# Graph attention and isomorphism layers on one core: x2 loaded ahead of chunk 1's adjacency, a halved last chunk, and six operand products on GpSimd

### What is the reference?

```python
def _L0_gnn_ref(h, adj, W, a):          # H = 4, FH = 32
    hp = (h @ W).reshape(n, H, FH)
    s = jnp.einsum('nhf,hf->hn', hp, a_src)
    d = jnp.einsum('nhf,hf->hn', hp, a_dst)
    e = jax.nn.leaky_relu(s[:, :, None] + d[:, None, :], ALPHA)
    e = jnp.where(adj[None, :, :] > 0, e, -jnp.inf)
    attn = jax.nn.softmax(e, axis=2)
    out = jnp.einsum('hij,jhf->ihf', attn, hp).reshape(n, H * FH)
    return jax.nn.elu(out)

def _cxin_conv(x, a, eps, W, b):        # L = 3
    ax = a @ x
    h = ax + (1.0 + eps[0]) * ax
    for i in range(L):
        h = jax.nn.relu(h @ W[i].T + b[i])
    return h

def _L1_gnn_ref(x1, x2, G1, G2, eps1, eps2, W1, b1, W2, b2, Wm, bm):
    out1 = _cxin_conv(x1, G1, eps1, W1, b1)
    out2 = _cxin_conv(x2, G2, eps2, W2, b2)
    merged = jnp.concatenate((out1, out2), axis=1)
    return merged @ Wm.T + bm

x = _layernorm(x + _L0_gnn_ref(x, adj, L0_gnn_W, L0_gnn_a), axis=-1)
x = _layernorm(x + _L1_gnn_ref(x, L1_gnn_x2, adj, adj, ...), axis=-1)
```

### What was edited?

GpSimd makes the products of blocks 2 to 7; the issue of chunk 1's adjacency waits until x2 has landed. In the second stage the layers of a chunk stand at other places in the next gathers. The last chunk's x2 branch (its transposes, its three layers) is done within the last gather, and its y branch goes in two halves of 256 columns: ScalarE takes one half's layers, VectorE the other's, and merge, norm and store are by halves, the second half's store issued by ScalarE. The loop over chunks ends one pair earlier on ScalarE and VectorE to make room for it.

```diff
+        def product(eng, j):
+
+            q = j % 2
+            if j >= PARTS:
+                eng.wait_ge(second_ready, j + 1 - PARTS)
+            eng.tensor_copy(part[j % PARTS][:, :, FH], vz_den[:, q, operand_tiles(j), :].rearrange(
+                "p t h -> p (t h)")).then_inc(den_cols, 1)
+            eng.tensor_tensor(part[j % PARTS][:, :, 0:FH],
+                              xw[:, operand_tiles(j), :].rearrange("p t (h f) -> p (t h) f", h=H),
+                              vz[:, q, operand_tiles(j), :].rearrange("p t h -> p (t h)").unsqueeze(2)
+                              .to_broadcast([P, GROUP * H, FH]), ALU.mult).then_inc(part_ready, 1)
...
         @block.gpsimd
...
             pool.partition_all_reduce(topall[:], top[:], P, RMAX).then_inc(topall_ready, 1)
+            pool.wait_ge(part_ready, 2)
+            for j in (2, 3, 4):
+                product(pool, j)
             pool.wait_ge(s_first_sums, 1)
+            pool.wait_ge(x2_landed, 16 * NB)
             load_chunk(1)
+            product(pool, 5)
             pool.wait_ge(x2_top, 1)
             pool.partition_all_reduce(x2top[:, 1:2], x2top[:, 0:1], P, RMAX).then_inc(x2_topall, 1)
...
+            for j in (6, 7):
+                product(pool, j)
             pool.wait_ge(x2_second, 1)
             load_chunk(2)
...
         @block.tensor
...
-            gather(2, 0, gin_masks[2], (ring_landed, 16), layers(0) + layers(1), 1)
-            gather(3, 1, gin_masks[3], (ring_landed, 32), layers(2), 2)
-            for p in range(4, NC):
-                gather(p, p % 2, gin_masks[p % 2], (mask_landed[p % 2], (p // 2 - 1) * 16), layers(p - 1), 2)
-            for step in layers(NC - 1):
-                step()
+            gather(2, 0, gin_masks[2], (ring_landed, 16),
+                   dict(zip((0, 1, 2, 3, 5, 6, 7), layers(0) + layers(1)[:L])))
+            gather(3, 1, gin_masks[3], (ring_landed, 32),
+                   dict(zip((0, 2, 4, 6, 7), layers(1)[L:] + layers(2))))
+            for p in range(4, NC - 1):
+                gather(p, p % 2, gin_masks[p % 2], (mask_landed[p % 2], (p // 2 - 1) * 16),
+                       dict(zip((1, 3, 5, 7), layers(p - 1))))
+
+            def last_x2_layer(l):
+                pe.wait_ge(last_x2_hid, l + 1)
+                pe.matmul(ps[:, 7, :], wt[:, L + l, :], hid[:, 6 + l % 2, :],
+                          start=True, stop=True).then_inc(last_x2_mlp, 1)
+
+            def last_layer(l):
+                for half in range(2):
+                    pe.wait_ge(last_hid[half], l + 1)
+                    pe.matmul(ps[:, 4 + half, 0:CH // 2], wt[:, l, :], hid[:, 4 + l % 2, last_cols[half]],
+                              start=True, stop=True).then_inc(last_mlp[half], 1)
...
+            rest = layers(NC - 2)
+            between = [rest[0], None, rest[1], lambda: last_x2_layer(0), rest[2], rest[3],
+                       lambda: last_x2_layer(1), lambda: last_x2_layer(2)]
...
+            for c in range(NC):
+                mm = add_neighbours(c, 1, gin_masks[1])
+                if c == NC - 1:
+                    mm.then_inc(last_gathered, 1)
+                if c == 1:
+                    turn_x2_sums(NC - 1, 1).then_inc(last_x2_turned, 1)
+                else:
+                    between[c]()
+            last_layer(0)
+            pe.wait_ge(last_x2_hid, L + 1)
+            for half in range(2):
+                last_merge(half, 1)
+            last_layer(1)
+            last_layer(2)
+            for half in range(2):
+                pe.wait_ge(last_hid[half], L + 1)
+                last_merge(half, 0).then_inc(last_merged[half], 1)
...
         @block.scalar
...
+            act.wait_ge(gin_done, NC - 1)
+            hidden(0)
+            hidden(1)
+            layer(0)
+            act.wait_ge(last_x2_turned, 1)
+            act.activation(hid[:, 6, :], ps[:, 3, :], ACT.Copy, scale=gain[:, 1:2]).then_inc(last_x2_hid, 1)
+            layer(1)
+            last_x2_layer(0)
+            layer(2)
+            act.wait_ge(o_var, NC - 1)
+            act.activation(std[:, 0:K], moments[:, :, 1], ACT.Sqrt, bias=ln_eps[:, 0:1]).then_inc(o_std, 1)
+            last_x2_layer(1)
+            last_x2_layer(2)
+            act.wait_ge(last_gathered, 1)
+            for half in range(2):
+                act.activation(hid[:, 4, last_cols[half]], ps[:, 2, last_cols[half]], ACT.Copy,
+                               scale=gain[:, 0:1]).then_inc(last_hid[half], 1)
+            for l in range(L):
+                act.wait_ge(last_mlp[0], l + 1)
+                act.activation(hid[:, 4 + (l + 1) % 2, last_cols[0]], ps[:, 4, 0:CH // 2], ACT.Relu,
+                               bias=bias[:, l:l + 1]).then_inc(last_hid[0], 1)
...
         @block.vector
...
             def open_stage():
 
-                product(0)
-                product(1)
+                product(dve, 0)
+                product(dve, 1)
...
             def feed_first_chunk(c):
 
-                if c == 0:
-                    for j in (2, 3, 4):
-                        product(j)
                 if c == 2:
                     second_parts(2)
                     x2_maximum()
-                    product(5)
                     second_parts(3)
                 if c == 3:
                     second_parts(4)
                     x2_scales()
                 if c == 4:
-                    product(6)
                     x2_rest()
-                    product(7)
                     second_parts(5)
...
+            for l in range(L):
+                dve.wait_ge(last_mlp[1], l + 1)
+                dve.tensor_scalar(hid[:, 4 + (l + 1) % 2, last_cols[1]], ps[:, 5, 0:CH // 2],
+                                  bias[:, l:l + 1], 0.0, ALU.add, ALU.max).then_inc(last_hid[1], 1)
```

More of the change, by code:

```diff
@@ L244, in gat_gin_resnorm_kernel @@
         o_ready = sem("o_ready")
+        last_x2_turned = sem("last_x2_turned")
+        last_x2_hid = sem("last_x2_hid")
+        last_x2_mlp = sem("last_x2_mlp")
+        last_gathered = sem("last_gathered")
+        last_hid = [sem(f"last_hid{half}") for half in range(2)]
+        last_mlp = [sem(f"last_mlp{half}") for half in range(2)]
+        last_merged = [sem(f"last_merged{half}") for half in range(2)]
+        last_var = [sem(f"last_var{half}") for half in range(2)]
+        last_std = [sem(f"last_std{half}") for half in range(2)]
+        last_o_ready = [sem(f"last_o_ready{half}") for half in range(2)]
+        last_stored = sem("last_stored")
         passed = sem("passed")
@@ L279, in gin_chunks @@
                 step(p, NC - KEPT + p, p)
-            with eng.Fori(0, (NC - KEPT) // 2) as i:
+            with eng.Fori(0, (NC - KEPT) // 2 - 1) as i:
                 step(i * 2 + 2, i * 2, 0)
                 step(i * 2 + 3, i * 2 + 1, 1)
+        last_c = NC - KEPT - 1
+        last_cols = [slice(half * CH // 2, (half + 1) * CH // 2) for half in range(2)]
+        last_k = [slice(half * K // 2, (half + 1) * K // 2) for half in range(2)]
         full = sums[:, :, 0:H * HB].rearrange("p t (h q g) -> p t h q g", h=H, q=4)
@@ L441, in _ @@
                 store(p - 3, p - 3 - KEPT)
-            with sp.Fori(5, NC) as p:
-                store(p, p - KEPT)
+            store(5, 5 - KEPT)
+            store(6, 6 - KEPT)
+            sp.wait_ge(last_o_ready[0], 1)
+            for b in range(NB):
+                sp.dma_start(out_v[last_c, b][:, 0:K // 2 * F],
+                             res[b * Q:(b + 1) * Q, 2, last_k[0], :].rearrange("p k f -> p (k f)")
+                             ).then_inc(out_stored, 16)
             sp.wait_ge(out_stored, NC * 16 * NB)
+            sp.wait_ge(last_stored, 16 * NB)
         @block.gpsimd
@@ L648, in add_neighbours @@
                     for q in range(2):
-                        pe.matmul(ps[:, 2 * par, :], ypart[:, c, q, k, :], masks[:, c, :, k],
-                                  start=(c == 0 and k == 0 and q == 0),
-                                  stop=(c == NC - 1 and k == K - 1 and q == 1))
+                        mm = pe.matmul(ps[:, 2 * par, :], ypart[:, c, q, k, :], masks[:, c, :, k],
+                                       start=(c == 0 and k == 0 and q == 0),
+                                       stop=(c == NC - 1 and k == K - 1 and q == 1))
+                return mm
             def turn_x2_sums(p, par):
@@ L657, in turn_x2_sums, with gather @@
                     mm = pe.transpose(ps[:, 2 * par + 1, k * P:(k + 1) * P], x2s[:, par, k, :], ident[:])
-                mm.then_inc(gin_done, 1)
-            def gather(p, par, masks, landed, work, every):
+                return mm
+            def gather(p, par, masks, landed, between):
                 wait_apart(pe, [landed,
@@ L666, in gather @@
                     add_neighbours(c, par, masks)
-                    if work and c % every == every - 1:
-                        work.pop(0)()
-                turn_x2_sums(p, par)
+                    if c in between:
+                        between[c]()
```

(83 more changed lines are left out.)

### Where does the old version spend its time?

How to read it: one execution, slowest core, us unless ns; L and a number is a source line. 1 busy time by engine, 2 the same in 40 slices (tenths; PEclk the granted TensorE clock), 3 DMA queues, 4 the chain that set the end, 5 groups by cost and what they waited for, 6 DMA issues and landing times.

```text
span 726.5 us, 17008 instructions
## 1 busy us (share of the span) xinstructions
PE 673.9 (93%) x7153; PEld 554.3 (76%) x7153; DVE 527.1 (73%) x876; ACT 523.6 (72%) x742; POOL 225.2 (31%) x237
## 2 busy tenths in 40 slices
PE   4444999999999999999999999999999999999985
PEld 4344998998999999999999999999974544455442
DVE  3898989999999999899899799898974020111112
ACT  2797999999989989998999999898522232322312
POOL 4500504558535519408435053251320000000000
PEclk9867999999999999999999999999999999999998
DMA  8999599509609807904921000000042113444001
GB/s 175 105 178 228 49 156 164 57 16 218 75 2 216 90 2 198 109 2 163 113 32 60 2 17 2 2 31 1 2 157 105 30 40 120 145 144 145 12 4 29
DMA packets 33062, 61.67 MB, mean 85 GB/s; under 512 B 4576, under 2 KB 26464, under 8 KB 30560
## 3 DMA queue, kind: packets, MB, share of 16 engines
q0 software_dynamic: 18432, 16.79, 24.9%
q1 hardware_dynamic: 14560, 43.85, 17.9%
HBM read 94.11 MB, written 16.84 MB: 153 GB/s over the span
## 4 chain that ended last, share of the span: by engine, by line
PE 73%; ACT 14%; DMA 6%; issue 3%; DVE 2%; POOL 1%; SPq 0%; DVEq 0%; ACTq 0%
PE ps L604 26%; PE ps L614 23%; PE ps L649 16%; ACT ring L719 13%; PE ps L631 6%; DMA mask<-in_L_gnn_x_dram 3%; DMA mask<-in_adj_dram 2%; PE ps L639 2%; POOL mask L459 1%; DMA xs<-in_x_dram 1%; PE ps L657 0%; ACT parts L726 0%; DVE stats L1168 0%; DVE parts L937 0%; DVE ring L1035 0%
## 5 line engine op out<-in xcount | busy, mean ns | idle before, releaser
L719 ACT ACTIVATE ring<-s_all,dbig 128x512 fp8e4<-128x512 f32 x589 | 431.1, 855 | 24.4 <-PE ps L604 24.4
L604 PE MATMUL ps<-parts,ring 128*128 128x132 f16 x4096 | 415.9, 223 | 29.5 <-DVE ring L1035 28.0
L614 PE MATMUL ps<-parts,maskT 128*128 128x260 f16 (+1 forms) x2048 | 387.7, 271 | 0.0
L604 PEld LDWEIGHTS ps<-parts,ring 128*128 128x128 fp8e4 x4096 | 324.2, 98 | 55.5 <-issue 30.4
L1053 DVE TENSOR_SCALAR ring<-s_all,dneg 128x512 uint8<-128x512 f32 x435 | 227.9, 618 | 18.3 <-PE ps L604 18.2
L614 PEld LDWEIGHTS ps<-parts,maskT 128*128 128x128 fp8e4 x2048 | 162.5, 98 | 0.0
L1035 DVE TENSOR_TENSOR ring<-ring,maskT 128x2048 int32<-128x2048 int32 x64 | 150.9, 2359 | 2.5 <-ACT ring L719 2.5
L1164 DVE TENSOR_TENSOR sums<-ps,xs 128x512 f32<-128x512 f32 x8 | 5.5, 692 | 134.8 <-PE ps L639 134.8
L459 POOL DMA_DIRECT2D mask<-in_adj_dram x128 | 78.4, 632 | 44.2 <-ACT uw L767 17.6
L649 PE MATMUL ps<-maskT,mask 128*128 128x512 fp8e4 x384 | 89.7, 387 | 0.0
L837 ACT ACTIVATE s_all<-ps,bias 128x512 f32<-128x512 f32 x48 | 33.0, 687 | 62.4 <-PE ps L631 62.4
(11 more groups left out here) (112 smaller groups left out, 350.3 us busy)
## 6 DMA issues: line engine op xcount, KB each, us to landing
mask<-in_adj_dram POOLq DMA_DIRECT2D x128, 128.0 KB, 13.5
mask_words<-maskT SPq DMA_DIRECT2D x6, 2048.0 KB, 7.9
maskT<-mask_words SPq DMA_DIRECT2D x4, 2048.0 KB, 9.5
s_all<-s_rows SPq DMA_DIRECT2D x7, 1024.0 KB, 9.4
ring<-mask_words SPq DMA_DIRECT2D x2, 2048.0 KB, 11.0
xs<-in_x_dram SPq DMA_DIRECT2D x8, 256.0 KB, 7.1
mask<-in_L_gnn_x_dram SPq DMA_DIRECT2D x4, 512.0 KB, 13.6
x_sums<-sums SPq DMA_DIRECT2D x8, 256.0 KB, 9.7
```

The source lines that it names most:

```text
L604: mm = pe.matmul(ps[:, bank, at:at + HB], ringf8[:, c % RING, h, cols, k], head_parts[:, c * K + k, h], start=(c == 0 and k == 0 and (h == ...
L614: mm = pe.matmul(ps[:, 2 * t + 1, HB:HB + width], maskTf8[:, par, c, cols, k], z_x2_part[:, c * K + k, r, 0:width], start=False, stop=done ...
L719: return act.activation(ringf8[:, c % RING, h, :, k], s_all[:, par, h, :], ACT.Relu, bias=dbig[:, c * K + k, h:h + 1], scale=STEP_GAIN, sa ...
```

### What were the times without the change?

| | |
|---|---|
| Median of 3 runs | 726.85 us (726.8 to 728.07) |
| Profiled execution, its own time | 728.49 us |
| Profiled execution, span | 726.5 us |
| TensorE matmul busy | 673.9 us (93%) |
| VectorE busy | 527.1 us (73%) |
| ScalarE busy | 523.6 us (72%) |
| GpSimd busy | 225.2 us (31%) |
| Chain that ended last | PE 73%, ACT 14%, DMA 6%, issue 3% |

### What was predicted before the run?

Bounds: ScalarE's lost time in the opening, TensorE's wait for hidden rows in the middle, late rows and layer latency at the end. 4.6 + 1.3 + 4.0 = 9.9 us, less 0.6 for hand-offs: 717.6 us, range 713.5 to 721.5.

### Did it help?

New time over old: 0.9941, so faster.

The kernel took 722.68 us in the median (722.4 to 724.31, 4 runs) against 727.19 us before on the same chip: a ratio of 0.9941, 95% interval 0.9923 to 0.9959. It is faster by 4.5 us (0.6%) instead of the forecast 9.3, and lies above the range (713.5 to 721.5).

What follows compares the result with a forecast made beforehand.

Steps and rivals of the forecast that it cites:

- The opening: First of three places: x2 landing earlier lets ScalarE make the scaled copy of x2 sooner; gain of 4.6 us.
- ScalarE's idle time in the opening is what the end can gain, not TensorE's: Opening: waits stay on ScalarE's comparisons until about 170 us, so its 4.77 us idle counts, not TensorE's 9.45.
- x2 alone on the queues lands near 47 us: Opening: x2, issued at 37.6 us without chunk 1's adjacency traffic, lands near 47 us instead of 57.92.
- GpSimd's products, its adjacency issues and the all-reduce end by about 62 us, before ScalarE asks: Opening: GpSimd's work, with 16 issues of about 0.55 us, ends by about 62 us; ScalarE asks at 65.9.
- VectorE loses six products of 1.22 us each and is the earlier for it: Opening: without six products on VectorE, TensorE starts its first group about 4 us earlier, which was counted as slack.
- The strongest way to the other side: Opening: GpSimd needs 5 us or more per product, ScalarE idles 12 us instead of 4.77; time 729 us.
- Middle, 1.3 us: At 583.64 us: a gather block before the layer removes TensorE's 1.38 us wait for hidden rows; gain 1.3 us.
- End, 4.0 us: Last chunk: x2 matmuls moved, 2 us wait removed, layer latency halved; gather done 707.5, end 722.5; gain 4.0 us.

### Why was the prediction half right?

**The main cause.** The forecast was 9.3 us of gain and 4.5 came. All that came is from the second stage. The opening, of which 4.6 us were expected, gave nothing, because its two parts cancel: x2 loaded ahead of chunk 1's adjacency brings a gain, and six products moved to GpSimd take it back, by making both GpSimd and VectorE late with x2's scale. With the products put back on VectorE the kernel took 719.07 us, a ratio of 0.9878 (0.984 to 0.9917) to the 728.28 us of the kernel before on the same chip; that is 9.2 us, the size of the forecast, and 3.6 us less than with the second stage alone changed (722.67 us). ScalarE's idle time ahead of the scaled copy of x2 was nil instead of 5.48 us, and the second stage began at 532.05 us, 5.4 us earlier than in the change and 4.5 earlier than in the kernel before, where 4.6 had been forecast. With three products on GpSimd that nobody uses added to that, it took 723.63 us (0.9943, 0.9924 to 0.9963), idled 4.72 us and began the second stage at 537.62.

**Step by step.**

- *ScalarE's idle time in the opening is what the end can gain, not TensorE's.* Right. In the change TensorE idled 7.51 us instead of 9.45 ahead of the third group and started its first group 1.9 us earlier (43.82 against 45.75), for nothing: ScalarE's copy began 0.98 us later, and the second stage 0.93 later. In all seven profiled kernels the second stage begins 465.8 to 465.9 us after the start of that copy, which itself lies anywhere from 66.26 to 71.86.
- *x2 alone on the queues lands near 47 us.* Nearly: 49 us instead of 57.9. The later adjacency of chunk 1 cost nothing: with the products on VectorE, VectorE, which turns it, never waited for it.
- *GpSimd's products, its adjacency issues and the all-reduce end by about 62 us, before ScalarE asks.* Wrong: this is the step of the 4.6 us that failed first, and in the change it is the one that ended last. The all-reduce ended at 70.93. The four products ahead of it took only 1.9 to 2.2 us each, but 6.97 us without work stood ahead of the first one and 9.06 us ahead of the all-reduce, and VectorE waited 3.00 us for it. A single addition of four columns put between the two all-reduces of a kernel with its products on VectorE showed the same gaps, 8.87 and 7.86 us. GPSIMD Engine Reference of the Trainium skill, section Instruction dispatch, says that the first call to a freshly loaded kernel pays a load of about 6 us that no instruction shows. The gaps here are longer, 7.0 to 9.3 us, and come back at every change from all-reduce to tensor product and from product to all-reduce, so the measured ones decide. What a gap costs is less than its length: with the small addition x2's all-reduce ended 4.7 us later than without it.
- *VectorE loses six products of 1.22 us each and is the earlier for it.* Wrong too, and the prediction put this cost at nothing without a reason. VectorE's comparisons, 0.51 us each, took 2.17 and 2.15 us where they met a product on GpSimd: eleven of them 7.82 us instead of 4.49. VectorE's making of the second operand part of block 3 took 3.87 us instead of 1.25 and ended 1.1 us behind GpSimd's product at 59.49. VectorE was through with its part at 67.97 (before it waited for the scale), only 2.1 us earlier than in the kernel before (70.07), though x2 had come 9 us earlier. With x2's all-reduce replaced by a copy, so that no such gap was left ahead of it, ScalarE still idled 3.04 us of 5.48 and the kernel took 722.93 us. SBUF — State Buffer of the Trainium skill, section Who interferes with whom, says that VectorE in its two-port modes, which tensor_scalar can enter, and GpSimd share one pair of ports: whoever comes first holds it for a whole instruction, and the other is blocked altogether. The traces agree: single comparisons last over four times as long and end 0.3 us behind the product they met, while their neighbours keep their 0.51 us; and a GpSimd product that ran beside VectorE's work took 5.17 us instead of 2.38.
- *The strongest way to the other side: GpSimd comes late.* The direction was right and its cause too narrow. It was tied to slow products (5 us each); they were fast, and GpSimd was late all the same.
- *Middle, 1.3 us.* Right: the wait of 1.38 us is gone, and the merges of the second-last gather stand 0.72 us earlier although the stage began 0.93 later, 1.65 us in all.
- *End, 4.0 us.* It gave 3.3 (from that merge on 41.5 us instead of 44.7). The layers of the last chunk take 4.28 instead of 8.08 us. Halving was expected; that TensorE's granted clock was 1.00 over them instead of 0.77 was not, and how much of the gain is due to it no run shows. The gather's end came about 1.3 us later than reckoned, 1.04 of them because TensorE waited, behind the first block of the last gather, for rows that ScalarE hands over late: it takes a square root for the chunk before first (685.16), as it did ahead of the last rows in the kernel before. Of the 2.81 us that TensorE had waited ahead of the first layer, 1.14 are left. With the second stage alone changed the kernel took 722.67 us, ratio 0.9932 (0.9909 to 0.9954): as fast as the whole change.

How the two hold-ups share the 5.48 us: the two lines run side by side and the later one counts, so they don't add up. By the rows of the change GpSimd alone would have left all 5.48 us, and VectorE alone 2.48 (5.48 less the 3.00 that it waited); this is an estimate that holds the other line fixed. By the run with a copy in place of the all-reduce VectorE leaves 3.04, but in it one more product fell into VectorE's comparisons ahead of the scale (3.75 instead of 2.09 us for five of them). So both have to go before the gain of the earlier x2 appears. The gap with VectorE undisturbed cost 0.35 us, in a kernel in which no product stood ahead of it. What the hold-up by the unused products would cost without any gap behind them was not tried, and neither was the change with its all-reduce placed so that no gap stands ahead of it.

### What carries over to other kernels?

Work moved to an idle engine isn't free of the busy one: before moving elementwise work to GpSimd, ask what VectorE does at that very time, and price each meeting with about the length of GpSimd's instruction (here delays of 1.7 and 2.6 us for products of 2.0 to 2.2). Ask also which kinds of instruction GpSimd would then alternate between, and look for idle stretches in its timeline without a releaser (here 7 to 9 us). And a change in several parts should be timed part by part: here the best kernel was the change without one of its three parts.

### What did the runs show of the hardware?

- GpSimd does no work for 7.0 to 9.3 us when it goes from an all-reduce to a tensor product and back, even with DMA issues in between. A copy straight after the all-reduce did not wait (the one at 70.81 us in the change), and the product behind that copy did (9.32 us). These are lengths of idle stretches; in the kernel with the unused products 1.5 of the 8.26 us ahead of the all-reduce were over before its input was ready (63.20). In the kernel before, such a stretch can be seen as well, once, ahead of the first combination of sums (10.53 us); in the change, whose last work before it was products, GpSimd started that combination 4.7 us earlier, 4.00 us after its last issue, when ScalarE released it.
- VectorE's 0.51 us comparison lasts 2.15 to 2.17 us when it meets a GpSimd product of 2.1 us, and a copy of 32 columns 1.94 instead of 0.19.
- A delay of ScalarE's copy of x2 near 70 us is found again, to 0.15 us, at the start of the second stage, in all seven kernels profiled.
